# Mixed attention: scores in three single PSUM banks read one head at a time, four banks for the maxima

### Which function is being tuned?

```python
# x: (8, 512, 256), ctx_512: (8, 1601, 128)
att = jnp.einsum('bhqd,bhkd->bhqk', q, k) * scale
att = jnp.where(causal[None, None], att, -jnp.inf)
y = jnp.einsum('bhqk,bhkd->bhqd', jax.nn.softmax(att, axis=-1), v)
attc = jnp.einsum('bhqd,bhkd->bhqk', qc, kc) * scale
y = y + jnp.einsum('bhqk,bhkd->bhqd', jax.nn.softmax(attc, axis=-1), vc)
```

### Which lines change?

The scores get three single banks instead of two pairs, and a bank is taken by one head in turn: head number e (counted over all steps) uses bank e modulo 3. Each head has an exponential of its own (up to 512 elements instead of 1024 in one instruction), and the matmul of head e waits until the exponential of head e - 3 has ended. Before, the two matmuls of a pair waited for the exponential of the same pair one chunk earlier. The bank that comes free goes to the ring of the maxima, four instead of three. The order of the instructions on TensorE stays.

```diff
--- before.py
+++ after.py
@@ -1089,9 +1089,9 @@
         y = r.sb("d_y", [P, 2, S], F32)
         rec = r.sb("d_rec", [P, 2, TT * 4], F32)
         mean = r.sb("d_mean", [P, TT * 4, HW], F32)
-        RING = 3
+        RING, BANKS = 4, 3
         pM = r.ps("d_pM", [P, RING, S])
-        pS = r.ps("d_pS", [P, 2, 2, S])
+        pS = r.ps("d_pS", [P, BANKS, S])
         pY = r.ps("d_pY", [P, S])
         in_self, in_cross, in_v, self_row, cross_row, stored = (
             [r.sem(f"d_{n}_{k}") for k in range(K)] for n in ("in_self", "in_cross", "in_v", "self_row", "cross_row", "stored"))
@@ -1148,6 +1148,10 @@
                 return 0, c, c * P, P
             return 1, c - TT, 0, P if c < CH - 1 else LAST
 
+        def score_number(it, c, h):
+
+            return (it * CH + c) * 4 + h
+
         def prob_slot(it, c):
 
             return (it * CH + c) % K
@@ -1197,7 +1201,7 @@
             for it in range(STEPS):
                 row(it, 1)
                 if it + 2 < STEPS:
-                    at_least(sp, st_done, it * 2 * CH)
+                    at_least(sp, st_done, it * 4 * CH)
                     load_self(it + 2)
                     load_cross(it + 2)
                     at_least(sp, pv_done, it * CH)
@@ -1287,9 +1291,10 @@
             for it in range(STEPS):
                 for c in range(CH):
                     _, _, lo, n = chunk(c)
-                    for j in range(2):
-                        act.wait_ge(st_done, (it * CH + c) * 2 + j + 1)
-                        nc.scalar.activation(prob[0:n, prob_slot(it, c), 2 * j:2 * j + 2, lo:S], pS[0:n, j, :, lo:S], ACT.Exp,
+                    for h in range(4):
+                        e = score_number(it, c, h)
+                        act.wait_ge(st_done, e + 1)
+                        nc.scalar.activation(prob[0:n, prob_slot(it, c), h, lo:S], pS[0:n, e % BANKS, lo:S], ACT.Exp,
                                              scale=HW ** -0.5).then_inc(exp_done, 1)
                     if c == 0 and it > 0:
                         copy_sums(it - 1, 1)
@@ -1363,16 +1368,21 @@
                 keys, qry = (kc, qc) if cross else (ks, qs)
                 if b == 0 and j == 0:
                     pe.wait_ge((cross_row if cross else self_row)[k], (it // K + 1) * 32)
-                at_least(pe, exp_done, (it * CH + c) * 2 + j - 1)
                 for a in range(2):
-                    last = nc.tensor.matmul(pS[0:n, j, a, lo:S], keys[k][half(a, PARTS + 1), j, b * P:b * P + n],
+                    e = score_number(it, c, 2 * j + a)
+                    at_least(pe, exp_done, e - BANKS + 1)
+                    last = nc.tensor.matmul(pS[0:n, e % BANKS, lo:S], keys[k][half(a, PARTS + 1), j, b * P:b * P + n],
                                             qry[k][half(a, PARTS + 1), j, lo:S], start=True, stop=bool(cross))
+                    if cross:
+                        last.then_inc(st_done, 1)
                 if not cross:
                     for s in range(2):
                         for a in range(2):
-                            last = nc.tensor.matmul(pS[:, j, a, lo:lo + P], g["id_half"][half(a, 64), s, :],
+                            e = score_number(it, c, 2 * j + a)
+                            last = nc.tensor.matmul(pS[:, e % BANKS, lo:lo + P], g["id_half"][half(a, 64), s, :],
                                                     g["mask_t_half"][half(a, 64), s, :], start=False, stop=s == 1)
-                last.then_inc(st_done, 1)
+                            if s == 1:
+                                last.then_inc(st_done, 1)
 
             def values(it, c):
                 cross, j, lo, n = chunk(c)
@@ -1381,7 +1391,7 @@
                     pe.wait_ge(in_v[k], (it // K + 1) * 32)
                 if j == 0:
                     at_least(pe, y_ready, 2 * it + cross)
-                pe.wait_ge(exp_done, (it * CH + c) * 2 + 2)
+                pe.wait_ge(exp_done, score_number(it, c, 3) + 1)
                 for h in range(4):
                     last = nc.tensor.matmul(pY[32 * h:32 * h + 32, lo:S], v[k][0:n, c, 32 * h:32 * h + 32],
                                             prob[0:n, prob_slot(it, c), h, lo:S], start=j == 0, stop=c in (TT - 1, CH - 1))
```

### What did one profiled run look like?

How to read it: one execution, slowest core, us unless ns; L and a number is a source line. 1 busy time by engine, 2 the same in 40 slices (tenths; PEclk the granted TensorE clock), 3 DMA queues, 4 the chain that set the end, 5 groups by cost and what they waited for, 6 DMA issues and landing times. The chain is left out here.

```text
span 3186.8 us, 48870 instructions
## 1 busy us (share of the span) xinstructions
PE 2852.3 (90%) x18338; PEld 1643.7 (52%) x18338; DVE 2229.8 (70%) x4417; ACT 1463.0 (46%) x1853; POOL 604.9 (19%) x698
## 2 busy tenths in 40 slices
PE   6979999997898868999999999999999999754497
PEld 5755565554665644444444444444444444343487
DVE  5657777776445437888888888888888888265453
ACT  1423333333222212666666666666666666510232
POOL 0027777777000000000000000000000000023232
PEclk7989999999999995999999999999999999866699
DMA  5864444443698886244244234234234232221143
GB/s 195 310 208 126 127 127 127 126 124 102 230 312 297 293 272 127 51 89 86 61 85 92 62 78 93 61 78 93 61 79 93 62 78 49 63 82 48 56 122 63
DMA packets 276604, 389.23 MB, mean 122 GB/s; under 512 B 50605, under 2 KB 166667, under 8 KB 272176
## 3 DMA queue, kind: packets, MB, share of 16 engines
q1 hardware_dynamic: 258544, 358.11, 42.1%
q0 software_dynamic: 8640, 11.58, 1.7%
q10 hardware_dynamic: 9216, 16.78, 1.4%
HBM read 225.33 MB, written 164.86 MB: 122 GB/s over the span
## 5 line engine op out<-in xcount | busy, mean ns | idle before, releaser
L1292 ACT ACTIVATE d_prob<-d_pS 128x1024 f32<-128x1024 f32 (+4 forms) x1088 | 991.4, 947 | 572.6 <-PE d_pS L1368 385.7
L1244 DVE TENSOR_REDUCE d_part<-d_pM 128x1 f32<-128x512 f32 x1536 | 976.3, 683 | 187.6 <-PE d_pM L1339 177.6
L1339 PE MATMUL d_pM<-d_kc,d_qc 48*128 48x512 f32 x1536 | 631.0, 485 | 16.0 <-DMA d_kc<-c1h 4.7
L1368 PE MATMUL d_pS<-d_qc,d_kc 49*128 49x512 f32 (+1 forms) x1664 | 569.1, 462 | 2.3 <-ACT d_prob L1292 2.3
L1386 PE MATMUL d_pY<-d_prob,d_v 128*32 128x512 f32 (+4 forms) x4352 | 566.9, 594 | 0.6 <-ACT d_prob L1292 0.6
L1339 PEld LDWEIGHTS d_pM<-d_kc,d_qc 48*128 48x128 f32 x1536 | 268.6, 193 | 469.2 <-DVE d_part L1244 277.8
L697 ACT ACTIVATE b_prob<-b_pS 128x1024 f32<-128x1024 f32 (+3 forms) x256 | 180.3, 704 | 380.8 <-PE b_pS L754 380.8
L1215 POOL TENSOR_TENSOR d_z<-d_z,d_mean 128x256 f32<-128x256 f32 x32 | 23.1, 723 | 1518.3 <-DVEq L1268 1518.3
L1368 PEld LDWEIGHTS d_pS<-d_qc,d_kc 49*128 49x128 f32 (+1 forms) x1664 | 266.9, 188 | 29.0 <-ACT d_prob L1292 19.8
L664 DVE RECIPROCAL b_rec<-b_pY 128x128 f32<-128x128 f32 x256 | 240.9, 944 | 50.8 <-PE b_pY L773 50.8
L753 PE MATMUL b_pS<-b_q,b_k 128*128 128x512 f32 (+3 forms) x512 | 205.8, 402 | 0.0
(11 more groups left out here) (254 smaller groups left out, 4447.6 us busy)
## 6 DMA issues: line engine op xcount, KB each, us to landing
b_q<-q0h SPq DMA_DIRECT2D x128, 256.0 KB, 4.0
d_v<-v SPq DMA_DIRECT2D x32, 1024.0 KB
d_kc<-c1h SPq DMA_DIRECT2D x128, 200.2 KB, 7.1
v<-c_vx SPq DMA_DIRECT2D x32, 768.0 KB
q0h<-a_qh SPq DMA_DIRECT2D x16, 1024.0 KB, 4.5
q0l<-a_ql SPq DMA_DIRECT2D x16, 1024.0 KB, 7.5
b_q<-q0l SPq DMA_DIRECT2D x64, 256.0 KB, 4.3
z<-b_z ACTq DMA_DIRECT2D x64, 256.0 KB, 2.0
```

Source lines behind the costliest of these rows:

```text
L1244: nc.vector.tensor_reduce(part[k][:, c, n:n + 1], pM[:, slot, :], AX.X, ALU.max, negate=True).then_inc(job_read, 1)
L1292: nc.scalar.activation(prob[0:n, prob_slot(it, c), 2 * j:2 * j + 2, lo:S], pS[0:n, j, :, lo:S], ACT.Exp, scale=HW ** -0.5).then_inc(exp_do ...
L1339: nc.tensor.matmul(pM[:, slot, :], qc[k][half(a, PARTS), j, t * P:(t + 1) * P], kc[k][half(a, PARTS), j, n * S:(n + 1) * S], start=True, s ...
L1368: last = nc.tensor.matmul(pS[0:n, j, a, lo:S], keys[k][half(a, PARTS + 1), j, b * P:b * P + n], qry[k][half(a, PARTS + 1), j, lo:S], start ...
```

### What were the times without the change?

| | before |
|---|---|
| time, median of 3 runs | 3181.0 us (3172.66 to 3188.45) |
| profiled execution | 3188.57 us, span 3186.8 us |
| granted TensorE clock, mean | 0.927 |
| PE busy | 2852.3 us (90%) |
| DVE busy | 2229.8 us (70%) |
| ACT busy | 1463.0 us (46%) |
| exponentials of the mixed attention, ACT L1292 | 991.4 us, x1088 |
| maxima of the cross scores, DVE L1244 | 976.3 us, x1536 |

### What was expected?

The prediction took a ScalarE loop through three score banks, 2.84 us a cross chunk, as the bound. 3181 us + 62 (cross chunks) + 32 (self chunks) - 32 (fourth maxima bank) = 3243 us, range 3130 to 3320 us.

### Did it help?

The kernel now needs 0.6% more time.

The changed kernel takes 3200.96 us (median of 6 runs, 3187.46 to 3211.56); the kernel before, run again beside it, takes 3182.07 us. The ratio is 1.006, with a 95% interval of 1.0037 to 1.0084: slower by about 19 us. Two executions in the experiments, of 3254.76 and 3642.70 us, were longer than the others of their kernel at a lower granted clock (0.90 and 0.70), and no reading here rests on them.

The account below looks back on a forecast made before the run.

Parts of the forecast that it names:

- the forecast's own sum: Whole kernel: 3181 us plus 62 for cross chunks, plus 32 for self chunks, minus 32 for waits given back, 3243 us.
- The ring of three closes the chunk: Cross chunks before the change: three maxima banks set the 2.69 us cycle, a job waiting 0.52 us for VectorE.
- Three score banks build a loop on ScalarE: Cross chunks: head 3's matmul waits for head 0's exponential; the loop takes 2.84 us, 0.15 more than before.
- the 62 us of the sum: Cross chunks: the loop's 0.15 us a chunk more, over 13 chunks and 32 steps, adds 62 us.
- The four exponentials of a chunk: ScalarE in a cross chunk: work grows by 0.46 us to 2.40, below the loop, so not a bound by itself.
- The self chunks lose 1 us a step: Self chunks: their mask matmuls now lie twice in the loop, an estimated 1 us a step more, 32 us.
- the fourth ring bank gives back 1 us at turns, sums and tails: Turns, sums and tails: the fourth maxima bank removes some waits, an estimated 1 us a step, 32 us less.

### Why was the prediction right in direction and wrong in size?

The forecast was 3243 us, 62 us more than before, with the range 3130 to 3320 us; the change cost 19 us (3200.96 against 3182.07 us, ratio 1.006, interval 1.0037 to 1.0084). That slower came out right was luck: a step without a fall of the clock became 0.28 us shorter (46.40 to 46.12 us), so the forecast's own sum, with the sizes that the traces show, comes to about -9 us over 32 steps. The loss comes from a place that the sum did not look at.

**The main cause** is the end of the stage: the 13 cross chunks of the last step, which have no maxima jobs beside them. They take 56.39 and 57.98 us in two traces of the changed kernel, against 30.74 us before, about 26 us more. Two things make that up. With three score banks for four heads, the exponential of head 0, head 3's matmul, the values and the next head 0 follow one another: 2.62 us a chunk at full clock, as measured with the extra matmuls told next, against 1.97 before. And the granted clock falls to 0.50 (1.2 GHz) there, which makes it 4.07 us: the values take 1.93 us instead of 1.07. Extra matmuls in the last step, at the places where the other steps have their jobs, which nobody reads, kept the clock at 1.00 and shortened the interval from 56.39 to 38.92 us. In the 10 us ahead of the interval, still at a granted clock of 1.00, TensorE was counted busy for 8.45 us in the first trace of the changed kernel, for 9.37 with the extra matmuls, and for 9.91 in the kernel before. The time of the whole kernel bears this out in one of the two kernels with extra matmuls. With the extra matmuls alone the ratio was 1.0043 (1.0019 to 1.0066), not clear of the changed kernel's 1.006; with them and the values moved ahead of heads 2 and 3 it was 1.0007 (0.9990 to 1.0023), where the changed kernel beside it had 1.0054 (1.0037 to 1.0072). That is 15 us, and the last intervals of that pair, 42.04 and 57.98 us, differ by 15.94. With four score banks and a ring of three, still one exponential per head, the last interval is 31.47 us and the ratio 1.0012 (0.9999 to 1.0025): it is the missing fourth score bank, and not the number of exponentials, that costs the time.

**The ring of three closes the chunk: right, and its wait is removed.** By the forecast a chunk took 2.69 us because a job waited 0.52 us until VectorE had freed one of the three banks of the maxima. With four banks that job starts together with head 3's matmul and shows no wait for VectorE. With three banks for the ring as well as for the scores a step without a fall of the clock takes 47.90 us, with four for the ring 46.12.

**Three score banks build a loop on ScalarE: right; its size, 2.84 us, is the step that failed.** The forecast added up 0.55 us from head 0's matmul to its exponential, 0.60 for that, 0.13 back to TensorE, 0.42 for head 3's matmul, 0.15 for the job behind it and 0.99 for the values. The loop measures 2.64 us, 0.05 less than before and not 0.15 more. Two terms were too long. The job behind head 3 was given 0.15 us of its own and takes none: both weight loads start at 2034.74. The exponential and the way back to TensorE were 0.60 + 0.13 us and are 0.65 together (2034.09 to 2034.74); the 0.13 had been taken from VectorE's answer. The other terms held: 0.57 to the exponential, 0.42 for head 3, 1.00 for the values. So the 62 us of the sum were not there; 13 chunks x 32 steps x -0.05 us is about -21 us. The four exponentials of a chunk, put at 4 x 0.60 = 2.40 us, take 2.06 us back to back; this did not enter the sum.

**The self chunks lose 1 us a step, and the fourth ring bank gives back 1 us at turns, sums and tails: both estimates about right.** From the first self chunk to the first cross chunk TensorE's weight loads for the scores run so, before (first fence) and after (second):

```profile
2057.82 0.18 PEld L1368 LDWEIGHTS d_pS<-d_qs,d_ks 49*128 49x128 f32 x1
...
2067.50 0.29 PEld L1368 LDWEIGHTS d_pS<-d_qc,d_kc 49*128 49x128 f32 x2
```

```profile
2041.58 0.18 PEld L1374 LDWEIGHTS d_pS<-d_qs,d_ks 49*128 49x128 f32 x1
...
2052.56 0.29 PEld L1374 LDWEIGHTS d_pS<-d_qc,d_kc 49*128 49x128 f32 x2
```

That is 9.68 us before and 10.98 after, 1.30 more; with three banks for the ring too it is 10.99 (1643.25 to 1654.24), so the fourth ring bank has no part in it. Since a step without a fall of the clock still shrinks from 46.40 to 46.12 us, the cross part gains 1.30 + 0.28 = 1.58 us; 13 x 0.05 = 0.65 of it is the loop, and the remaining 0.93 us, found by subtraction, are waits elsewhere. The kernel with three banks for both agrees: its chunk takes 2.70 us (1662.37 to 1665.07), so of the 1.78 us that the fourth ring bank is worth there 13 x 0.06 = 0.78 lie in the chunks and 1.00 elsewhere.

**What the sum left out.** It multiplied one chunk by all 32 steps. The last step has no jobs, so neither the old ring nor VectorE limits it, and there the two score layouts differ most. And it took the clock as given. In the trace of the kernel before, a step with jobs takes about 46.4, 47.8 or 49.1 us, the longer ones with a granted clock of 0.96 or 0.93 in the mean; with three score banks and four for the ring those in which the clock falls take 47.4 to 51.1 us. The 30 steps with jobs together took 1429.58 us before, and 1402 to 1437 us in five traces in which their code is the changed kernel's but for the extra matmuls at the very end in two of them (1416.9 in the mean). -12.7 us there and +26 in the last interval make +14 us, beside 17 to 19 measured. The kernel before was traced in one of its longer executions (3188.57 us, the median being 3182.07); if those 6 us lie in the same 30 steps, the sum is about +20. The two longest of the five traces (1426.29 and 1436.67 us) come from one chip, 1401.83 and 1413.81 from another, too few to say whether the chip matters. What decides how often the clock falls in a step with jobs is open; the single traces differ by more than the whole result.

The Trainium skill, page "TensorE: Matmul & The Clock Gate", in its section on the HAM clock gate, gives two states of the array clock, 1.2 and 2.4 GHz, of which the slow one is the default. The traces agree on the levels: granted 0.50 and 1.00, with the values at 1.93 and 1.07 us.

### What carries over to other kernels?

Where two engines hand buffers to each other in a fixed order, write down every loop of waits, not only the one that binds: freeing one (a ring of three) shows the next (three score banks), and a loop sized from neighbouring rows can be off by more than the gain. Look at the first and last iterations by themselves: where the filler work is missing, a buffer with one bank less costs its full price. An engine that waits a little in every turn may also lose its clock, and then the loop grows with it, here from 2.62 to 4.07 us a chunk.

### What did the runs show of the hardware that was not expected?

- Half clock can hold through a long stretch of steady work: in the last 13 chunks of the changed kernel the granted clock was 0.50 for about 50 us, although the profile counts TensorE as busy 9.48 of 10 us there (2720 to 2730 us). In the kernel before, at 9.59 of 10 us (2740 to 2750 us), it was 1.00. With the values moved ahead of heads 2 and 3 it rose again within the same stage, at about 2763 us, 34 us into the interval.
- Adding work to the engine shortened the stretch: 237 matmuls in 38.92 us at a granted clock of 1.00, against 185 in 56.39 us at 0.52.
- Two matmuls on different halves of the rows, a score and a job, started in the same instant (weight loads both at 2034.74), and the values followed 0.42 us later (2035.16), as long as they took behind a job alone before the change (2003.07 to 2003.49), as if the second were free.
